# Attention scores on TensorE: the plain scores of each step move to the two heads that the turned scores of that step leave out

## Chip, cores and metric

One core of one Trainium2 chip. The metric is the device time of one execution in microseconds (us). The engines in question are TensorE (PE, with its weight loads PEld), VectorE (DVE), ScalarE (ACT), GpSimd (POOL) and the DMA queue of SyncE (SP).

## What is computed

The reference takes x of 16 x 512 x 128 in float32, normalises it, and adds to x a mixture-of-experts part and an attention part. The change touches the attention alone, which is

```
xn = layernorm(x); xa = layernorm of xn with gain and bias
q, k, v = xa @ Wq + bq, xa @ Wk + bk, xa @ Wv + bv      # 16 heads of 8 columns each
attn = q . k / sqrt(8)              for each batch entry and head: 512 x 512 scores
w = softmax(attn); y = w @ v
x + y + ffn(xn)
```

## The kernel before

The kernel runs in four blocks, one after the other: routing, the shared experts, the routed experts, and the attention block, in which the change lies and which begins about 480 us into the span. Only that block is told here.

**Units and steps.** The attention goes over 16 batch entries. Of each it takes the 16 heads in four *groups* (`g`) of four heads. A group has 16 *units*: four heads `j` by four blocks of 128 tokens. A unit `k` is head `j = k % 4` and block `n = k // 4`. Each unit's scores are computed twice. The *plain* scores (`scores`, L489) have 128 query tokens as rows and 512 keys as columns; VectorE takes their row maxima (`take_maxima`, L681), which become the shift of the softmax. The *turned* scores (`scores_turned`, L498) have 128 keys as rows and 512 queries as columns, with the shift already in them; ScalarE takes their exponential (L641), and the product with the values (`values`, L511) uses that. Plain scores run two groups ahead of the turned ones.

**Where a head lies in the array.** Each head's q and k stand as four terms of 8 rows, 32 partitions in all, so that a group's four heads fill the 128 partitions of `q_stack[:, g]` and `k_stack[:, g]`: head `j` has the partitions `32*j` to `32*j + 31`. A score matmul reads 32 partitions of each and is placed at `tile_position=(32*j, 0)`: it uses one quarter of the array's rows and all of its columns. `values` is placed the other way: all 128 rows and 32 columns per head, four heads beside one another, each in two passes (eight MATMUL rows in the trace for a step).

**TensorE's order** is written out in the program, and TensorE takes it strictly as written. Each group has eight steps `s`, and a step is:

```
scores_turned(b, g, 2 * s); scores_turned(b, g, 2 * s + 1)
scores(..., g2, 2 * s);     scores(..., g2, 2 * s + 1)      # g2 = (g + 2) % 4
values(...)                                                 # three steps behind
```

The turned units of an even step are heads 0 and 1, those of an odd step heads 2 and 3. Before the change the plain units of the same step are the same two heads. In addition there are, after `values`: at step 0 the turning of the 16 columns of maxima (`turn_maxima`, L520), which waits until VectorE has taken all maxima of the group before; at step 4 of groups 0 and 2 the turning of an output (`turn_output`, L462); and five preparations of later batch entries: "vt" at (group 0, step 6), "xa" at (1, 4), "q" at (2, 4), "k" at (3, 0), "v" at (3, 4) (L462 and L480 to L482).

**Rings and waits.** The plain scores go through four PSUM banks (`ps_s`): `s_free` lets use number `use` start when VectorE has freed use `use - 4` (semaphore `s_freed`). The maxima's turning and the output's turning take a bank of the same ring. The turned scores and the preparations go through three banks (`ps_t`), freed by ScalarE (`t_freed`). VectorE's order is fixed as well: the reduces in the order of the units, after unit 1 the shift (`make_shift`, L686), and after unit 9 of groups 0 and 2 the output (`finish_output`, L693 and L702). The shift goes by DMA into row 3 of each head's q rows, one group ahead of its use.

A lead-in fills the plain scores of the first two groups before batch entry 0, where nothing else is ready. The last two groups of the last batch entry have no plain scores.

Of the kernel before, what the change touches and what calls it, by code (L numbers as in the profile page):

```python
# [31 lines left out]
GROUP = 4  # L32
# [11 lines left out]
def hinted_loop(nc, eng, first, end):  # L44
    return nc.Fori(first, end, engines=OrderedEngineSet([eng.engine]), hint_back_edge=True)
# [60 lines left out]
def attention_block(nc, env):  # L106
# [13 lines left out]
    with ExitStack() as ctx:  # L120
# [76 lines left out]
        def fixed(v):  # L197
            return isinstance(v, int)

        def at_start(b, g=0):  # L200
            return fixed(b) and b == 0 and g == 0

        def at_end(b, g=3):
            return fixed(b) and b == B - 1 and g == GROUPS - 1
# [7 lines left out]
        def ahead(b, g):  # L212
            return not fixed(b) or b * GROUPS + g + 2 < G_ALL
# [19 lines left out]
        def prep_unit(kind, n):  # L233
            if fixed(n) and n < 2 and (kind, n) != ("vt", 1):
                at = n * len(LEAD_KINDS) + LEAD_KINDS.index(kind)
                return at, at % BANKS
            b = n - 1 if kind == "vt" else n - 2
            (g, s), = [at for at, name in EXTRA.items() if name == kind]
            off = t_off(b, g, 2 * s + 1) + 1
            return t_base(b) + off, t_bank(b, off)  # L240
# [13 lines left out]
        def s_use(b, par, kind, g, k=0):  # L254
            off = s_slots(b).index((kind, g, k))
            if fixed(b):
                at = (LEAD_S if b == 0 else LEAD_S - 1 + b * PER_S) + off
                return at, at % SLOTS_S
            return b * PER_S + (LEAD_S - 1 + off), (par * PER_S + LEAD_S - 1 + off) % SLOTS_S
# [3 lines left out]
        def out_use(b, par, g):  # L263
            return (LAST_OUT, LAST_OUT % SLOTS_S) if fixed(b) and b == B else s_use(b, par, "out", g)

        def batches(eng, body):

            body(0, 0)
            body(1, 1)
            with hinted_loop(nc, eng, 1, B // 2 - 1) as pair:  # L270
                body(pair * 2, 0)
                body(pair * 2 + 1, 1)
            body(B - 2, 0)
            body(B - 1, 1)
# [6 lines left out]
        def _(sp):  # L281
# [37 lines left out]
            def body(b, par):  # L319
                for g in range(GROUPS):  # L320
# [6 lines left out]
                    if has_next(b):  # L327
                        sp.wait_ge(t_filled, t_base(b) + (t_off(b, g, UNITS - 1) + 1))
                        load_stacks(b + 1, 1 - par, g)

            batches(sp, body)
            store_total(B - 1, (B - 1) % 2)
            for stored in total_stored:
# [4 lines left out]
        def _(pool):  # L338
# [90 lines left out]
            def body(b, par):  # L429
# [7 lines left out]
                if prepares(b):  # L437
                    split_xa(b + 2)
                    split_q(b + 2, par)
                    split_k(b + 2, par)  # L440

            batches(pool, body)
            take_picks(B - 1)
            gather(B - 1)
# [4 lines left out]
        def _(pe):  # L449
# [5 lines left out]
            def s_free(use):  # L455

                if not (fixed(use) and use < SLOTS_S):
                    pe.wait_ge(s_freed, use - (SLOTS_S - 1))
# [24 lines left out]

            def scores(use, at, g, k):

                n, j = k // GROUP, k % GROUP
                s_free(use)
                rows = slice(j * ROWS, (j + 1) * ROWS)
                pe.matmul(ps_s[:, at, :], q_stack[rows, g, n * P:(n + 1) * P], k_stack[rows, g, :],  # L489
                          start=True, stop=True, tile_position=(j * ROWS, 0)).then_inc(s_filled, 1)  # L490
# [56 lines left out]
            def body(b, par):  # L547
                for g in range(GROUPS):
# [6 lines left out]
                    for s in range(STEPS):  # L555
# [18 lines left out]
                        if kind:  # L574
                            prep(kind, b + (1 if kind == "vt" else 2))

            batches(pe, body)
            for s in range(PV_LAG):
                m, h = divmod(s - PV_LAG, 2)
# [76 lines left out]
        @block.vector  # L656
        def _(dve):
            dve.memset(ps_out[:, :], 0.0).then_inc(consts_ready, 1)
            dve.wait_ge(params_loaded, 16 * PARAM_DMAS)
            dve.tensor_copy(wp_hi[:, :, :], wp_raw[:, :, :]).then_inc(consts_ready, 1)  # L660
            dve.wait_ge(consts_ready, 2)
            dve.tensor_scalar(bq_scaled[:, :], vec[:, 2:3], SCALE, None, ALU.mult)
            dve.tensor_tensor(wp_lo[:, :, :], wp_raw[:, :, :], wp_hi[:, :, :].bitcast(F32),
                              ALU.subtract).then_inc(consts_ready, 1)

            dve.wait_ge(t_freed, prep_unit("xa", 0)[0] + 1)
            dve.tensor_copy(xaT_hi[:, :], xaT[:, :]).then_inc(xa_hi_ready, 1)
            dve.memset(v_one[:, :, :, :, 0:PAIR_ROWS], 0.0)
            dve.memset(v_one[:, :, :, :, 2 * PAIR_ROWS:3 * PAIR_ROWS], 0.0)
            dve.memset(v_one[:, :, :, :, 2 * PAIR_ROWS - 1:2 * PAIR_ROWS], 1.0)  # L670
            dve.wait_ge(t_freed, prep_unit("q", 0)[0] + 1)
            dve.tensor_copy(q_terms[:, 0, HI_SLOTS_Q[0]:HI_SLOTS_Q[1] + 1, :],
                            qT[:, :].rearrange("p (o t) -> p o t", o=1).broadcast_to([P, 2, T])).then_inc(hi_terms, 1)
            dve.wait_ge(t_freed, prep_unit("k", 0)[0] + 1)
            dve.tensor_copy(k_terms[:, 0, HI_SLOTS_K[0]:HI_SLOTS_K[1] + 1:2, :],
                            kT[:, :].rearrange("p (o t) -> p o t", o=1).broadcast_to([P, 2, T])).then_inc(hi_terms, 1)

            def take_maxima(use, at, par, k):
                dve.wait_ge(s_filled, use + 1)
                n, j = k // GROUP, k % GROUP  # L680
                dve.tensor_reduce(maxima[:, par, j * NB + n:j * NB + n + 1], ps_s[:, at, :], AX_X,  # L681
                                  ALU.max).then_inc(s_freed, 1)

            def make_shift(use, at, par):
                dve.wait_ge(s_filled, use + 1)
                dve.tensor_scalar(shift[:, par, :], ps_s[0:UNITS, at, 0:P], -1.0, None,  # L686
                                  ALU.mult).then_inc(s_freed, 1)

            def finish_output(use, at, n, g, par):

                dve.wait_ge(s_filled, use + 1)
                o = ps_s[:, at, :].rearrange("p (n j r) -> p n j r", n=NB, r=ROWS)
                dve.reciprocal(recip[:, :, :, :], o[:, :, :, DH:2 * PAIR_ROWS:PAIR_ROWS]).then_inc(recip_ready, 1)  # L693
                if not (fixed(n) and n < 2):

                    dve.wait_ge(total_step, (n - 1) * TOTAL)
                dve.wait_ge(recip_ready, n * 2 + (g // 2 + 1))
                for i in range(2):
                    dst = attn[:, par, :, (g + i) * GROUP * DH:(g + i + 1) * GROUP * DH].rearrange(
                        "p n (j d) -> p n j d", d=DH)  # L700
                    rb = recip[:, :, :, i:i + 1].broadcast_to([P, NB, GROUP, DH])
                    op = dve.tensor_tensor(dst, o[:, :, :, i * PAIR_ROWS:i * PAIR_ROWS + DH], rb, ALU.mult)  # L702
                op.then_inc(s_freed, 1)

            use = 0
            for G in range(2):
                for k in range(UNITS):
                    take_maxima(use, use % SLOTS_S, G, k)
                    use += 1
                    if (G, k) == (1, 1):  # L710
                        make_shift(use, use % SLOTS_S, 0)
                        use += 1

            def body(b, par):
                for g in range(GROUPS):
                    for k in range(UNITS):
                        if ahead(b, g):
                            take_maxima(*s_use(b, par, "unit", g, k), g % 2, k)
                        if k == 1 and not at_end(b, g):
                            make_shift(*s_use(b, par, "max", g), (g + 1) % 2)  # L720
                        if k == 9 and g == 2:
                            finish_output(*s_use(b, par, "out", g), b, 0, par)
                        if k == 9 and g == 0 and not at_start(b):
                            finish_output(*s_use(b, par, "out", g), b - 1, 2, 1 - par)

            batches(dve, body)
            dve.wait_ge(s_freed, LAST_OUT)
            finish_output(*out_use(B, 0, 0), B - 1, 2, (B - 1) % 2)
# [931 lines left out]
```

## Time and profile before

| | |
|---|---|
| runs | 1258.04 us median of 3 (1257.87 to 1258.41) |
| profiled execution | 1259.29 us, of which the span of its instructions is 1256.2 us |
| busy in the span | PE 90%, DVE 80%, ACT 70%, POOL 49% |
| granted TensorE clock, mean | 0.94 |

The profile comes from one execution. A row that groups instructions gives: line, engine, operation, output and inputs, count, busy time and mean length of one, and the idle time ahead of them with who ended it. The timeline merges instructions of one kind that follow one another: its second column is the time from the first one's start to the last one's end. The start of a MATMUL whose weights were not loaded ahead includes their loading.
### The profile page before, as it was taken

The numbers are of one execution on the slowest core, as the hardware profiler recorded it, in microseconds if no ns is written. First come the engines' busy times: TensorE is split into PE (matmuls) and PEld (weight loads), VectorE is DVE, ScalarE is ACT, GpSimd is POOL, SyncE is SP. The second block draws the span as 40 slices with busy tenths as digits, with TensorE's granted clock in tenths as the row PEclk, the third lists the DMA queues.
The fourth block names the chain that finished last, engine by engine and source line by source line (L and its number), as shares of the span: only waits on it lengthen the run. The fifth ranks groups of instructions, "written<-read, shape, count | busy, mean of one in ns | idle before, by whom it ended". The sixth has DMA issues, their size and how long they took to land.

```text
span 1256.2 us, 28256 instructions
## 1 busy us (share of the span) xinstructions
PE 1131.8 (90%) x8392; PEld 607.3 (48%) x8392; DVE 1007.3 (80%) x1914; ACT 882.1 (70%) x1624; POOL 615.7 (49%) x583
## 2 busy tenths in 40 slices
PE   3499996089999966999999999999999999999997
PEld 1277885067888853333444444444444444444332
DVE  6599975057887866669999999999999999999992
ACT  4455664067777741568888888888888888888887
POOL 4467777533333322235634644654653653563732
PEclk9799999589999985569999999999999999999999
DMA  7033633156666633113233323332333233323420
GB/s 223 26 103 122 206 126 115 42 155 177 177 186 183 185 95 67 26 36 77 65 67 84 67 58 78 68 69 65 76 72 66 65 76 68 68 67 68 94 51 28
DMA packets 111243, 117.66 MB, mean 94 GB/s; under 512 B 11600, under 2 KB 77520, under 8 KB 111184
## 3 DMA queue, kind: packets, MB, share of 16 engines
q1 hardware_dynamic: 102992, 100.14, 31.3%
q0 software_dynamic: 8192, 16.79, 4.4%
q8 instruction: 30, 0.49, 0.2%
q14 instruction: 29, 0.24, 0.1%
HBM read 47.68 MB, written 30.93 MB: 63 GB/s over the span
## 4 chain that ended last, share of the span: by engine, by line
PE 55%; issue 3%; ACT 2%; POOL 1%; DVE 1%; DMA 1%; POOLq 0%; ACTq 0%; SPq 0%; DVEq 0%
PE ps_out L511 21%; PE ps_t L498 17%; PE ps_s L489 9%; PE ps_t L462 2%; PE ps_s L462 1%; PE ps_t L480 1%; PE ps_s L520 1%; PE ps_t L481 1%; PE ps_t L482 1%; DVE maxima L681 1%; ACT oT L622 1%; ACT probs L641 1%; POOL routed L361 1%; DMA q_stack<-q_terms 0%; POOL xaT_lo L392 0%
## 5 line engine op out<-in xcount | busy, mean ns | idle before, releaser
L681 DVE TENSOR_REDUCE maxima<-ps_s 128x1 f32<-128x512 f32 x1024 | 641.1, 685 | 79.9 <-PE ps_s L489 75.8
L641 ACT ACTIVATE probs<-ps_t 128x512 f32<-128x512 f32 x1024 | 552.3, 596 | 93.4 <-PE ps_t L498 81.8
L511 PE MATMUL ps_out<-probs,v_one 128*18 128x256 f32 x4096 | 328.4, 394 | 8.1 <-ACT oT L622 4.7
L498 PE MATMUL ps_t<-q_stack,k_stack 32*128 32x512 f32 x1024 | 274.5, 505 | 1.4 <-ACT probs L641 1.4
L489 PE MATMUL ps_s<-k_stack,q_stack 32*128 32x512 f32 x1024 | 226.9, 414 | 7.4 <-DMA q_stack<-q_terms 6.1
L498 PEld LDWEIGHTS ps_t<-q_stack,k_stack 32*128 32x128 f32 x1024 | 107.9, 185 | 196.8 <-ACT probs L641 142.9
L1226 POOL DMA_INDIRECT slots_dram<-xn,slot_in x128 | 135.6, 1059 | 61.1 <-issue 41.2
L511 PEld LDWEIGHTS ps_out<-probs,v_one 128*18 128x18 f32 x4096 | 69.5, 96 | 186.1 <-ACT probs L641 113.3
L361 POOL DMA_INDIRECT routed<-routed_dram,slot_tile x128 | 123.4, 964 | 36.9 <-issue 34.7
L1421 POOL TENSOR_TENSOR t_w<-t_w_raw,t_w 128x768 fp32r<-128x768 f32 x39 | 72.2, 1851 | 130.8 <-ACT t_w L1517 130.8
L489 PEld LDWEIGHTS ps_s<-k_stack,q_stack 32*128 32x128 f32 x1024 | 119.9, 192 | 15.0 <-DVE maxima L681 7.0
L398 POOL TENSOR_TENSOR q_terms<-qT,ones 128x1024 fp32r<-128x1024 f32 x15 | 28.4, 1894 | 140.5 <-ACT qT L600 140.5
L1525 ACT ACTIVATE t_gate<-t_ps_h 128x512 f32<-128x512 f32 x78 | 47.1, 604 | 49.1 <-PE t_ps_h L1469 46.1
L389 POOL TENSOR_TENSOR xaT_hi<-xaT,ones 128x512 fp32r<-128x512 f32 x15 | 15.6, 1040 | 131.5 <-ACT xaT L596 131.5
L1565 DVE TENSOR_TENSOR t_x_lo<-t_ps_in,t_x_hi 128x512 fp32r<-128x512 f32 x39 | 27.0, 691 | 58.2 <-ACT t_x_hi L1510 58.2
L1583 DVE TENSOR_TENSOR t_p_lo<-t_prod,t_p_hi 128x512 fp32r<-128x512 f32 x78 | 62.7, 805 | 13.3 <-ACT t_p_hi L1532 13.3
L1525 ACT ACTIVATE s_gate<-s_ps_h 128x512 f32<-128x512 f32 x64 | 38.4, 599 | 47.9 <-PE s_ps_h L1469 46.9
L1467 PE MATMUL t_ps_h<-t_x_hi,t_w 128*128 128x512 f32 x156 | 62.9, 403 | 2.3 <-DVE t_x_lo L1565 2.3
L1576 DVE TENSOR_TENSOR t_prod<-t_ps_h,t_gate 128x512 f32<-128x512 f32 x78 | 53.4, 684 | 13.9 <-ACT t_gate L1525 8.2
L1441 PE MATMUL t_ps_in<-ident,t_xt 128*128 128x128 f32 x156 | 24.3, 280 | 43.6 <-DMA t_xt<-slots_dram 43.6
L1469 PE MATMUL t_ps_h<-t_x_hi,t_w 128*128 128x512 f32 x156 | 62.1, 398 | 0.0
L1468 PE MATMUL t_ps_h<-t_x_lo,t_w 128*128 128x512 f32 x156 | 61.6, 395 | 0.0
(172 smaller groups left out, 1690.6 us busy)
## 6 DMA issues: line engine op xcount, KB each, us to landing
k_stack<-k_terms SPq DMA_DIRECT2D x64, 256.0 KB, 3.7
q_stack<-q_terms SPq DMA_DIRECT2D x64, 256.0 KB, 4.1
t_w_raw<-experts_dram SPq DMA_DIRECT2D x39, 384.0 KB, 3.3
t_xt<-slots_dram SPq DMA_DIRECT2D x39, 256.0 KB, 3.8
routed_dram<-t_y_out SPq DMA_DIRECT2D x39, 256.0 KB, 3.4
xn<-x_dram SPq DMA_DIRECT2D x16, 256.0 KB, 5.3
s_xt<-xnT SPq DMA_DIRECT2D x16, 256.0 KB, 2.9
s_res<-x_dram SPq DMA_DIRECT2D x16, 256.0 KB, 3.1
```

What stands on the lines that cost most here:

```text
L361: pool.indirect_dma_start(routed[:, k, t, :], None, routed_dram, bass.IndirectOffsetOnAxis(ap=slot[:, k, t:t + 1], axis=0)).then_inc(gathe ...
L489: pe.matmul(ps_s[:, at, :], q_stack[rows, g, n * P:(n + 1) * P], k_stack[rows, g, :], start=True, stop=True, tile_position=(j * ROWS, 0)). ...
L498: pe.matmul(ps_t[:, t_bank(b, off), :], k_stack[rows, g, m * P:(m + 1) * P], q_stack[rows, g, :], start=True, stop=True, tile_position=(j ...
L511: mm = pe.matmul(ps_out[j * ROWS:j * ROWS + 2 * PAIR_ROWS, cols], v_one[:, par, m, g * GROUP + j, c0:c0 + 2 * PAIR_ROWS], probs[:, m, j, c ...
L641: act.activation(probs[:, m, j, :], ps_t[:, t_bank(b, off), :], ACT.Exp).then_inc(t_freed, 1)
L681: dve.tensor_reduce(maxima[:, par, j * NB + n:j * NB + n + 1], ps_s[:, at, :], AX_X, ALU.max).then_inc(s_freed, 1)
L1226: pool.indirect_dma_start(slots_dram, bass.IndirectOffsetOnAxis(ap=slots[k][:, t:t + 1], axis=0), xn[:, t, :], None).then_inc(scattered, 16)
L1421: pool.tensor_tensor(w[:, q % W_RING, 1], w_raw[:, q % 2], w[:, q % W_RING, 0].bitcast(F32), ALU.subtract).then_inc(w_lo_ready, 1)
L1467: pe.matmul(bank, w_hi, x_hi[:, q % 2, :], start=True, stop=False)
L1469: pe.matmul(bank, w_lo, x_hi[:, q % 2, :], start=False, stop=True).then_inc(ready, 1)
L1525: act.activation(gate[:, (q * U + u) % RING, :], ps_h1[:, u % 2, :], ACT.Silu).then_inc(gate_ready, 1)
L1583: dve.tensor_tensor(p_lo[:, r, :], prod[:, r, :], p_hi[:, r, :].bitcast(F32), ALU.subtract).then_inc(p_lo_ready, 1)
```

## The change

A helper `other_pair` turns the head index by two, and both the plain score matmul and the maximum of it use it. Unit `k` of the plain scores is now head `(k + 2) % 4` of block `k // 4`. In an even step the plain units are heads 2 and 3, in an odd step heads 0 and 1, while the turned units stay as they were. The matmul reads other partitions and stands at another `tile_position`; its bank, its place in TensorE's order and its waits are the same, and so are those of the reduce, which writes another column of `maxima`. The number and order of the instructions on every engine are those of before; the sixteen columns of maxima are complete at the same point.

```diff
+        def other_pair(k):
+            return (k + 2) % GROUP
+
...
             def scores(use, at, g, k):
 
-                n, j = k // GROUP, k % GROUP
+                n, j = k // GROUP, other_pair(k)
                 s_free(use)
                 rows = slice(j * ROWS, (j + 1) * ROWS)
                 pe.matmul(ps_s[:, at, :], q_stack[rows, g, n * P:(n + 1) * P], k_stack[rows, g, :],
...
             def take_maxima(use, at, par, k):
                 dve.wait_ge(s_filled, use + 1)
-                n, j = k // GROUP, k % GROUP
+                n, j = k // GROUP, other_pair(k)
                 dve.tensor_reduce(maxima[:, par, j * NB + n:j * NB + n + 1], ps_s[:, at, :], AX_X,
                                   ALU.max).then_inc(s_freed, 1)
```

## Rows read from the trace of the kernel before

**Rows 1.** Windows by stage: length, busy of PE, PEld, DVE, ACT, POOL, then PEclk, DMA

```profile
510.00:550.00 40.00, 40.00 (x221) 13.35 (x218) 23.77 (x39) 20.98 (x39) 2.31 (x2) 0.50 0.17 34
550.00:570.34 20.34, 20.34 (x170) 8.23 (x166) 16.51 (x29) 15.38 (x29) 11.92 (x14) 0.92 0.18 41
570.34:1167.64 597.30, 590.85 (x5374) 246.10 (x5370) 548.74 (x963) 496.88 (x924) 311.21 (x325) 1.00 0.32 70
1167.64:1210.00 42.36, 41.76 (x404) 15.60 (x401) 41.26 (x75) 36.02 (x68) 22.04 (x26) 1.00 0.37 85
```

**Rows 2.** Chain that ended last, by line, over 570.34 to 1167.64 us

```profile
by line: PE ps_out L511 38.0%; PE ps_t L498 30.8%; PE ps_s L489 15.2%; PE ps_t L462 2.6%; PE ps_s L462 2.6%; PE ps_t L480 2.0%; issue 1.8%; PE ps_s L520 1.8%; PE ps_t L482 1.5%; PE ps_t L481 1.5%; ACT oT L622 1.3%; ACT probs L641 0.9%; ACTq
```

**Rows 3.** Timeline, PE and PEld, one step: start us, length us, what

```profile
901.00 0.50 PE L498 MATMUL ps_t<-q_stack,k_stack 32*128 32x512 f32 x2
901.11 0.19 PEld L489 LDWEIGHTS ps_s<-k_stack,q_stack 32*128 32x128 f32 x2
901.33 0.40 PE L489 MATMUL ps_s<-k_stack,q_stack 32*128 32x512 f32 x2
...
901.66 0.63 PE L511 MATMUL ps_out<-probs,v_one 128*18 128x256 f32 x8
...
902.22 0.55 PE L498 MATMUL ps_t<-q_stack,k_stack 32*128 32x512 f32 x2
```

**Rows 4.** Groups by line over 570.34 to 1167.64 us, DVE and ACT

```profile
L681 DVE TENSOR_REDUCE maxima<-ps_s 128x1 f32<-128x512 f32 x833 | 522.6, 685 | 47.7 <-PE ps_s L489 43.7
L641 ACT ACTIVATE probs<-ps_t 128x512 f32<-128x512 f32 x833 | 449.6, 596 | 65.7 <-PE ps_t L498 59.2
```

**Rows 5.** Lead-in at half clock, timeline and line L489: four plain scores

```profile
482.47 0.80 PE L489 MATMUL ps_s<-k_stack,q_stack 32*128 32x512 f32 x4 [6.10 <-DMA q_stack<-q_terms]
...
L489 PE MATMUL ps_s<-k_stack,q_stack x4: 787/790/792, 482.5 to 482.5; 32*128 32x512 f32 x4
```

**Rows 6.** Timeline, DVE, batch entries 14 and 15

```profile
1200.96 0.27 DVE L686 TENSOR_SCALAR shift<-ps_s 16x128 fp32r<-16x128 f32 x1
1201.16 9.68 DVE L681 TENSOR_REDUCE maxima<-ps_s 128x1 f32<-128x512 f32 x16
1210.76 0.27 DVE L686 TENSOR_SCALAR shift<-ps_s 16x128 fp32r<-16x128 f32 x1
...
1216.20 0.35 DVE L693 RECIPROCAL recip<-ps_s 128x32 f32<-128x32 f32 x1
...
1217.06 4.86 DVE L681 TENSOR_REDUCE maxima<-ps_s 128x1 f32<-128x512 f32 x8
```

**Rows 7.** Timeline, ACT, eight exponentials that had their scores ready

```profile
507.64 4.03 ACT L641 ACTIVATE probs<-ps_t 128x512 f32<-128x512 f32 x8
```

**Rows 8.** Timeline, PE, the output's turning and the q preparation, group 2

```profile
919.77 0.66 PE L462 MATMUL ps_s<-ident,oT 128*128 128x128 f32 x4
...
921.06 0.49 PE L498 MATMUL ps_t<-q_stack,k_stack 32*128 32x512 f32 x2
```

**Rows 9.** Timeline, PE, turning of maxima: start of entry 0, of entry 1

```profile
506.20 0.28 PE L520 MATMUL ps_s<-ident,maxima 128*16 128x128 f32 x1
...
570.34 0.28 PE L520 MATMUL ps_s<-ident,maxima 128*16 128x128 f32 x1
```

**Rows 10.** Timeline, PE at half clock, one step, and the matmuls at the rise

```profile
538.33 0.79 PE L498 MATMUL ps_t<-q_stack,k_stack 32*128 32x512 f32 x2
538.92 0.63 PE L489 MATMUL ps_s<-k_stack,q_stack 32*128 32x512 f32 x2
539.48 1.06 PE L511 MATMUL ps_out<-probs,v_one 128*18 128x256 f32 x8
540.47 0.79 PE L498 MATMUL ps_t<-q_stack,k_stack 32*128 32x512 f32 x2
...
552.25 0.78 PE L480 MATMUL ps_t<-xaT_hi,wp_hi 128*128 128x512 f32 x1
...
553.57 0.50 PE L498 MATMUL ps_t<-q_stack,k_stack 32*128 32x512 f32 x2
```

## The prediction

> **What bounds the kernel now.** I read the windows by stage first [rows 1]. The attention block has one long even stretch, 570.34 to 1167.64 us: batch entries 1 to 13, 597.30 us, so 45.95 us for an entry (four groups of eight steps). There TensorE is busy for 590.85 of the 597.30 us, VectorE for 548.74 (92%), ScalarE for 496.88 (83%), and the granted clock is 1.00. Before it lies a second stage to keep apart: from 510 to 550 us TensorE is busy all of the time at a granted clock of 0.50 (1.2 GHz), and VectorE only 59% of it. Entry 0 takes 64.14 us from its first turning of maxima to that of entry 1 [rows 9]. The chain of the even stretch is TensorE's own: values 38.0%, turned scores 30.8%, plain scores 15.2%, and ScalarE about 2% [rows 2]. VectorE's reduces waited 43.7 us for the plain scores and ScalarE's exponentials 59.2 us for the turned ones [rows 4]. So TensorE is the bound, and VectorE stands close behind.
>
> Next, one step [rows 3]. The two turned matmuls take 0.50 us as a pair, and run beside one another: at half clock a pair takes 0.79 us [rows 10] and one score matmul 0.79 [rows 5]. The plain pair's weights load from 901.11, under the turned pair, but its matmuls start only at 901.33, 0.33 us after the turned ones. Values start 0.33 us later, and take 0.56 us until the next step at 902.22: a step is 1.22 us. Thirty-two steps are 39.0 us of the 45.95; the other 6.9 us are the turnings and preparations, and waits.
>
> **What the change does to a step.** The plain pair of a step now uses other array rows than the turned pair. Are four such matmuls run beside one another? The lead-in shows it: four plain scores of heads 0 to 3, issued together, take 0.80 us where each is 0.79 long [rows 5]. That was at half clock and for one kind of score, but the turned ones have the same shape, and the banks differ in both cases. I take it as it stands. A packed step then has one weight load ahead (0.11 us: 901.00 to 901.11) and, from the start of the streams to the values, the 0.33 us that stand now between plain scores and values: 0.44, and 0.56 for the values, 1.00 us instead of 1.22. Nothing is added and no order changes; no instruction of VectorE, ScalarE, GpSimd or a DMA queue moves. If TensorE were alone, 32 x 0.22 = 7.0 us would be saved in an entry, to 38.9 us.
>
> **What is late next.** VectorE. Where it has always its next scores, 16 reduces run without a pause, and from shift to shift a group takes 1210.76 - 1200.96 = 9.80 us [rows 6]. A group with an output adds 1217.06 - 1216.20 = 0.86 us. An entry is therefore 4 x 9.80 + 2 x 0.86 = 40.9 us for VectorE at the least. In steps: 9.60 / 8 = 1.20 us, against 1.00 for the packed TensorE. So TensorE is going to wait for a free bank in plain steps, at the second plain score, with the values, the next turned pair and so ScalarE behind it. ScalarE bears this: exponentials with scores at hand come every (4.03 - 0.60) / 7 = 0.49 us [rows 7], 0.98 for a step.
>
> The gain hangs on whether the turnings and preparations, which now lengthen the entry, fit into the 0.20 us per step that TensorE gains on VectorE. Four banks are what VectorE can live on. When the second plain score of a step gets its bank, VectorE has three reduces before it needs that result, 1.80 us, and four, 2.40 us, before it needs the first result of the next step. That next result comes after 0.44 + 0.56 + 0.50 = 1.50 us plus what stands between. So 0.9 us of other work passes without a pause of VectorE. The largest piece is the output's turning with the q preparation, 921.06 - 919.77 = 1.29 us [rows 8]; but in that place VectorE has its 0.86 us of output to do, and the excess is covered. Only around the other preparations, and where ScalarE's copy of the output holds up the values, can some tenths remain: I put 0.4 us for an entry. That is 41.3 us instead of 45.95: 4.65 us, times 13 entries, 60.5 us. The lower end of this term is no pause, 40.9, 65.7 us gained; the upper end is half of VectorE's present pauses kept: they are 43.7 / 13 = 3.4 us an entry, half of it 1.7, and 42.6 us gives 43.6 gained. I choose near the lower end because the count of banks says so.
>
> Entry 14 (1167.64 to 1210.00) has no preparations and takes 42.36 us with VectorE busy 41.26 [rows 1]; it can only come to 41.1, 1.3 us. The last groups have no plain scores, and everything ahead of 506 us is as before: zero. The lead-in's plain scores wait for the DMA and VectorE, and its order of heads makes no difference.
>
> **Entry 0.** A step at half clock takes 540.47 - 538.33 = 2.14 us: 0.59 to the plain scores, 0.56 to the values, 0.99 for them [rows 10]. Packed, it has its weight load (0.16, what 0.59 leaves above 512 columns at 1.2 GHz, 0.43), 0.56 and 0.99: 1.71 us, 0.43 less. Two ends. If the clock stays low until the place where it rose, at the q preparation of the third group (552.25 to 553.57), about 17 steps gain 0.43, which is 7 us, and the rest of the entry about 2: 9 us. If the clock rises soon after values have begun to be issued (511 us), the entry takes VectorE's 40.9 us, some 3 us for its slow start and 2 us more for the steps until the rise: 46 us instead of 64, 18 us gained. Before it rose TensorE had been busy without a pause for 40 us [rows 1], and what came new were the matmuls of the preparation, which use all rows and columns of the array, one behind the other. Packing too lays more of the array's work into a microsecond: a step's in 1.71 instead of 2.14 us. So I take the early rise, 18 us, and keep 9 for the range.
>
> **Sum.** 60.5 + 1.3 + 18 = 79.8 us. The profiled execution's span goes from 1256.2 to 1176.4 and its time from 1259.29 to 1179.5. The median of the runs is 1.25 us under the profiled execution: 1178 us.
>
> **The rivals.**
> *VectorE is the bound already.* In the step alone VectorE stands at 1.20 us against 1.22. If the turnings and preparations stop it as they do now, the step's gain is 32 x 0.02 = 0.6 us an entry, 8 us, and with 9 to 18 us from entry 0 the result is 1232 to 1241 us. For it: VectorE is 92% busy. Against it: it waited 43.7 us for plain scores, so these pauses are TensorE's, and four banks cover 0.9 us. The Trainium skill, TensorEngine Tiling (Array Packing), Performance Considerations, says that packing speeds up TensorE but not what empties PSUM; by that rule alone the even stretch would hardly move.
>
> *The clock falls: slower.* TensorE now waits about 0.2 us a step, and its streams lie on top of one another, so that within a step it works for less of the time. If the grant went to 0.50 in the even stretch, the step would be 1.71 us and an entry 32 x 1.71 = 54.7 us plus at least the 6.9 us of other work, 62, which is 16 us more than now. All 13 entries: 1258 - 18 + 208 = 1448 us. At 4.65 gained against 16 lost, with entry 0's 18 us, it turns slower when more than about 30% of the stretch is at half clock. Against it: the half-clock stage of before had TensorE busy 40.00 of 40.00 us [rows 1], so time with a matmul in flight did not raise the clock; and in the even stretch the same matmuls pass in less time than now, 41.3 instead of 45.95 us an entry. The Trainium skill, TensorE: Matmul & The Clock Gate, Part 1, says that the gate follows how busy the engine has been; read as time with a matmul in flight, it speaks for this rival.
>
> *No packing of turned with plain scores.* If the second pair waits for the first whatever its rows, nothing changes: 1258 us. For it: the plain pair has always stood behind the turned one in this trace, and no row shows the two kinds together. Against it: the lead-in's four.
>
> **How the numbers follow.** Main course 0.82 (with its own range 1171 to 1204: 65.7 + 2 + 20 gained at best, 43.6 + 1 + 9 at least); VectorE's bound as now 0.08; clock 0.05; no packing 0.05. For 8 in 10 I take 1168 to 1212, which holds the main course and a bit of what lies between it and the first rival. A difference of 0.2%, 2.5 us, is about what can be told from no change here. Faster: 0.82 + 0.08 = 0.90; same 0.05; slower 0.05.
>
> **What would show it.** In the profile of the changed kernel: the turned and plain pairs of a step start within some hundredths of a microsecond where a bank is free, and values 0.44 us later; the even stretch has about 41.3 us an entry, VectorE near 99% busy, its wait for plain scores down from 43.7 to some 5 us, and TensorE with waits for L681 of about 0.2 us a step; PEclk is 1.00 there, and already from about 516 us. Wrong would be: plain scores still 0.33 us behind the turned ones; VectorE's pauses at the preparations as long as now; reduces longer than 0.60 us each, as four banks are written at once while it reads; PEclk 0.50 in the even stretch.

## The result and the profile after

The changed kernel takes 1216.62 us (median of 4 runs, 1216.02 to 1217.63) against 1257.95 us beside it; the ratio is 0.9675 with a 95% interval of 0.9658 to 0.9691. It is faster by 41.3 us where 80 were forecast, and 4.6 us above the forecast's range. The profiled span is 1214.2 us instead of 1256.2. Every median here and below is that of the fast runs alone: two executions of e2 near 1293 us, one of e7 at 4578 us and one of the kernel before at 1292 us lie far above their like and are left out.

First the windows by stage, as in [rows 1]: entry 0, entry 1, entries 2 to 13, and entry 14, each from the first turning of its maxima to the next entry's.

```profile
504.46:549.46 45.00, 42.91 (x397) 16.80 (x394) 41.23 (x72) 39.06 (x74) 16.51 (x19) 0.92 0.23 47
549.46:592.23 42.77, 41.64 (x418) 16.92 (x414) 41.53 (x75) 37.62 (x72) 24.14 (x26) 1.00 0.35 76
592.23:1127.32 535.09, 528.18 (x4960) 233.40 (x4956) 499.95 (x889) 452.55 (x853) 286.92 (x301) 1.00 0.32 72
1127.32:1168.14 40.82, 39.27 (x405) 15.93 (x401) 40.46 (x75) 35.74 (x68) 22.44 (x26) 1.00 0.39 89
```

Entry 0 came from 64.14 to 45.00 us [rows 9], 19.1 us. Entries 1 to 13 came from 597.30 to 42.77 + 535.09 = 577.86 us, 19.4 us. Entry 14 came from 42.36 to 40.82 us. What is left of the 42.0 us, 2.0, is nearly all an attention block that began 1.7 us earlier. So the miss is in entries 1 to 13, and there is a mark in it: entry 1 takes 42.77 us, the twelve after it 535.09 / 12 = 44.59 us each, with the same work.

The timeline of TensorE at the start of entry 1, where the packed step is seen clean (start, length, what):

```profile
551.00 0.50 PE L501 MATMUL ps_t<-q_stack,k_stack 32*128 32x512 f32 x2
551.00 0.50 PE L492 MATMUL ps_s<-k_stack,q_stack 32*128 32x512 f32 x2
551.43 0.63 PE L514 MATMUL ps_out<-probs,v_one 128*18 128x256 f32 x8
551.99 0.69 PE L501 MATMUL ps_t<-q_stack,k_stack 32*128 32x512 f32 x2
552.18 0.50 PE L492 MATMUL ps_s<-k_stack,q_stack 32*128 32x512 f32 x2
553.25 0.63 PE L514 MATMUL ps_out<-probs,v_one 128*18 128x256 f32 x8 [0.56 <-ACT oT L625]
```

Turned and plain scores start together, values come 0.43 us later, the next step 0.99 us after the first: in [rows 3] that was 0.33, 0.66 and 1.22. The second step has the turned pair spread to 0.69 us: the second of the two started 0.19 us late. Its values stand 0.56 us for ScalarE's copy of the output.

Now one of the later entries: TensorE's weight loads in two steps of entry 7 and the start of a third.

```profile
826.62 0.18 PEld L501 LDWEIGHTS ps_t<-q_stack,k_stack 32*128 32x128 f32 x2
826.63 0.18 PEld L492 LDWEIGHTS ps_s<-k_stack,q_stack 32*128 32x128 f32 x2
827.06 0.14 PEld L514 LDWEIGHTS ps_out<-probs,v_one 128*18 128x18 f32 x8 [0.24 <-issue]
827.62 0.38 PEld L501 LDWEIGHTS ps_t<-q_stack,k_stack 32*128 32x128 f32 x2 [0.42 <-issue]
827.89 0.33 PEld L492 LDWEIGHTS ps_s<-k_stack,q_stack 32*128 32x128 f32 x2
828.46 0.13 PEld L514 LDWEIGHTS ps_out<-probs,v_one 128*18 128x18 f32 x8 [0.24 <-ACT probs L644]
829.02 0.18 PEld L501 LDWEIGHTS ps_t<-q_stack,k_stack 32*128 32x128 f32 x2 [0.42 <-ACT probs L644]
```

The first step is as good as in entry 1 (values after 0.43 us). In the second the turned pair is late by 0.20 us again, and then the two plain loads no longer start together, the pair lasting 0.33 us where it lasts 0.18 in the first step: the step is 829.02 - 827.62 = 1.40 us. Between these loads stand register operations of TensorE's sequencer, which the profile lists under the line of `s_free`, over entries 2 to 13:

```profile
L461 PEldq ALU_OP  x730: 32/32/32, 593.6 to 1125.0; - x183
```

They compute the value that a wait asks for: entries 0, 1, 14 and 15 are written out with constants, entries 2 to 13 are a loop, where it depends on the loop's register. Another 813 stand under the line of `t_free` (L456), for the turned scores and the preparations. The groups by line over entries 1 to 13 answer to [rows 4]:

```profile
L684 DVE TENSOR_REDUCE maxima<-ps_s 128x1 f32<-128x512 f32 x833 | 516.2, 679 | 35.5 <-PE ps_s L492 29.5
L644 ACT ACTIVATE probs<-ps_t 128x512 f32<-128x512 f32 x833 | 442.4, 598 | 48.5 <-PE ps_t L501 47.2
```

VectorE still waits 29.5 us for plain scores (43.7 before); the forecast had 5.

### The profile page after: what moved, and what is told of

Same layout as the page of the kernel before. It is cut to its first block, busy times and chain, and to the rows that moved or that the text cites. A ratio compares the mean times of both kernels' runs of the same rounds, so it can differ in the third digit from the quotient of the medians.

```text
span 1214.2 us, 28256 instructions
## 1 busy us (share of the span) xinstructions
PE 1087.2 (90%) x8392; PEld 605.4 (50%) x8392; DVE 998.2 (82%) x1914; ACT 873.5 (72%) x1624; POOL 615.0 (51%) x583
## 4 chain that ended last, share of the span: by engine, by line
PE 49%; DVE 4%; issue 3%; ACT 3%; POOL 2%; DMA 1%; POOLq 0%; ACTq 0%; SPq 0%; DVEq 0%
PE ps_out L514 20%; PE ps_t L501 19%; PE ps_s L492 4%; DVE maxima L684 3%; ACT probs L644 2%; PE ps_t L465 1%; PE ps_s L465 1%; PE ps_t L483 1%; PE ps_s L523 1%; PE ps_t L485 1%; ACT oT L625 1%; PE ps_t L484 1%; POOL routed L364 1%; DMA q_stack<-q_terms 0%; POOL xaT_lo L395 0%
## 5 line engine op out<-in xcount | busy, mean ns | idle before, releaser
L684 DVE TENSOR_REDUCE maxima<-ps_s 128x1 f32<-128x512 f32 x1024 | 633.2, 679 | 50.0 <-PE ps_s L492 43.5
L644 ACT ACTIVATE probs<-ps_t 128x512 f32<-128x512 f32 x1024 | 543.4, 598 | 61.9 <-PE ps_t L501 57.9
L514 PE MATMUL ps_out<-probs,v_one 128*18 128x256 f32 x4096 | 321.9, 387 | 11.1 <-ACT oT L625 8.0
L501 PE MATMUL ps_t<-q_stack,k_stack 32*128 32x512 f32 x1024 | 308.4, 497 | 1.5 <-ACT probs L644 1.4
L492 PE MATMUL ps_s<-k_stack,q_stack 32*128 32x512 f32 x1024 | 293.8, 504 | 7.4 <-DMA q_stack<-q_terms 6.1
L501 PEld LDWEIGHTS ps_t<-q_stack,k_stack 32*128 32x128 f32 x1024 | 132.4, 182 | 204.7 <-ACT probs L644 85.2
L492 PEld LDWEIGHTS ps_s<-k_stack,q_stack 32*128 32x128 f32 x1024 | 128.6, 185 | 16.5 <-DVE maxima L684 8.2
L1586 DVE TENSOR_TENSOR t_p_lo<-t_prod,t_p_hi 128x512 fp32r<-128x512 f32 x78 | 63.0, 809 | 13.3 <-ACT t_p_hi L1535 13.3
L1520 ACT ACTIVATE t_w<-t_w_raw 128x768 fp32r<-128x768 f32 x39 | 32.7, 837 | 41.2 <-DMA t_w_raw<-experts_dram 41.2
```

Of the source, the lines that this page charges most:

```text
L501: pe.matmul(ps_t[:, t_bank(b, off), :], k_stack[rows, g, m * P:(m + 1) * P], q_stack[rows, g, :], start=True, stop=True, tile_position=(j ...
L514: mm = pe.matmul(ps_out[j * ROWS:j * ROWS + 2 * PAIR_ROWS, cols], v_one[:, par, m, g * GROUP + j, c0:c0 + 2 * PAIR_ROWS], probs[:, m, j, c ...
L644: act.activation(probs[:, m, j, :], ps_t[:, t_bank(b, off), :], ACT.Exp).then_inc(t_freed, 1)
L1586: dve.tensor_tensor(p_lo[:, r, :], prod[:, r, :], p_hi[:, r, :].bitcast(F32), ALU.subtract).then_inc(p_lo_ready, 1)
```

## The experiments

**Written-out waits.** The program of TensorE alone is written out for all entries, in the changed kernel (e1) and in the kernel before (e2); the other engines keep their loops.

```diff
+        def written_out(body):
+            for b in range(B):
+                body(b, b % 2)
...
-            batches(pe, body)
+            written_out(body)
```

> The changed kernel with TensorE's program of the attention written out for all 16 batch entries, so that its waits are constants instead of register values; the other engines keep their loops. Theory A (in the loop TensorE now computes the awaited values of its waits late, 80 and 112 ns ahead of the plain scores in every second step): the loop's entries come from 44.56 us to the 42.77 us that the written-out entry 1 takes, times 12 entries: 21 us less, about 1196 us, and plain weight loads follow the turned ones at 3 to 4 ns. Theory B (what slows the later entries against entry 1 is other work, GpSimd's or DMA's, that only runs from entry 2 on): within 3 us of 1216.6.

> The kernel before, with TensorE's attention program written out in the same way. Theory A: there the computing was hidden under the plain pair's wait for the array rows, so nothing or up to 3 us is gained, about 1255 to 1258 us. If the computing cost the same before, about 20 us less, 1238 us, and the change's own gain would not have been hurt by it.

e1: 1196.85 us, ratio 0.9509 (0.9493 to 0.9525). e2: 1260.9 us, ratio 1.0024 (1.0012 to 1.0037). Entries 2 to 13 of e1; then entry 0 and entries 2 to 13 of e2:

```profile
595.14:1109.58 514.44, 500.82 (x4961) 202.44 (x4957) 497.35 (x889) 451.81 (x854) 286.97 (x300) 1.00 0.34 76
```

```profile
505.93:574.46 68.53, 68.03 (x396) 24.70 (x394) 43.01 (x72) 39.95 (x73) 16.85 (x20) 0.57 0.15 32
620.21:1173.89 553.68, 545.54 (x4960) 215.33 (x4957) 506.12 (x889) 458.51 (x853) 286.88 (x300) 1.00 0.32 70
```

e1's entries take 514.44 / 12 = 42.87 us, what entry 1 takes, and 19.8 us are gained in all. In e2 they take 46.14, not less than the 45.96 of before. So the same computing costs 1.72 us an entry in the packed kernel and nothing in the old one, where the plain pair started 0.33 us behind the turned one anyway. Theory B, that other work slows the later entries, is out: GpSimd is as busy in both. e2 was to gain nothing or up to 3 us, and is 2 us slower. In its profiled execution, one of the longer ones, 4.4 us of that are in entry 0 (68.53 us at 0.57 of the clock): the q preparation passed at half clock, and the clock rose only at the k preparation, 11 us later, as the values show. Whether the other executions of e2 did the same is not known.

```profile
554.22 1.06 PE L515 MATMUL ps_out<-probs,v_one 128*18 128x256 f32 x8
...
564.37 0.63 PE L515 MATMUL ps_out<-probs,v_one 128*18 128x256 f32 x8
```

The rest of what e1 still lacks can be seen in its own steps (timeline of TensorE with one of its weight loads, group 3 of an entry):

```profile
720.27 0.84 PE L505 MATMUL ps_t<-q_stack,k_stack 32*128 32x512 f32 x2
720.61 0.18 PEld L505 LDWEIGHTS ps_t<-q_stack,k_stack 32*128 32x128 f32 x1 [0.16 <-ACT probs L648]
720.62 0.49 PE L496 MATMUL ps_s<-k_stack,q_stack 32*128 32x512 f32 x2
721.04 0.63 PE L518 MATMUL ps_out<-probs,v_one 128*18 128x256 f32 x8
721.60 0.50 PE L505 MATMUL ps_t<-q_stack,k_stack 32*128 32x512 f32 x2
...
722.59 0.68 PE L505 MATMUL ps_t<-q_stack,k_stack 32*128 32x512 f32 x2
722.77 0.49 PE L496 MATMUL ps_s<-k_stack,q_stack 32*128 32x512 f32 x2
723.20 0.63 PE L518 MATMUL ps_out<-probs,v_one 128*18 128x256 f32 x8
723.76 0.28 PE L527 MATMUL ps_s<-ident,maxima 128*16 128x128 f32 x1
```

The plain loads are together now, but the steps are 1.33, 0.99 and 1.17 us, 1.16 on the mean: the second turned matmul of the first and third is 0.34 and 0.18 us late. There are three banks for turned scores, so it waits for the exponential of the first unit of the step before. That of the unit begun at 721.60 ran from 722.12 to 722.72, and the late matmul loaded its weights at 722.77: the way round takes 1.17 us, longer than a step of 0.99. In the first step ScalarE was later still, as it had just emptied the v preparation.

**Packing in one part of the program.** `scores` and `take_maxima` use the other pair only in entry 0 (e3), or only from entry 1 on (e4):

```diff
+        def packs(b):
+            return fixed(b) and b == 0        # e3; e4: not (fixed(b) and b == 0)
...
-                                scores(*s_use(b, par, "unit", g, k), g2, k)
+                                scores(*s_use(b, par, "unit", g, k), g2, k, packs(b))
```

> Plain scores on the other two heads in batch entry 0 alone; entries 1 to 15 as in the kernel before. Theory: entry 0 goes from 64 to 45 us since the clock is granted at 2.4 GHz about 36 us earlier, and stays so: about 19 us less than before, 1239 us. Rival: the clock is held high only by the packing of later entries, and falls again: near 1256 us or more.

> Plain scores on the other two heads from entry 1 on; entry 0 as in the kernel before. Theory: entry 0 keeps its 64 us with half clock, the rest gains what it gained in the changed kernel (13 entries at about 1.5 us, 2 us more in entry 1, 2 to 3 in the last two): about 22 to 23 us less than before, 1235 us; e3's and e4's gains add up to the whole 41 us.

e3: 1239.67 us, ratio 0.9850 (0.9833 to 0.9866). e4: 1237.21 us, ratio 0.9831 (0.9815 to 0.9848). Against 1258.96 us beside them that is 19.3 and 21.8 us, together 41.0, as much as the whole change. e3's entry 0 and its entries 2 to 13:

```profile
507.64:552.58 44.94, 43.45 (x397) 17.33 (x393) 41.39 (x72) 39.03 (x74) 16.44 (x19) 0.90 0.23 48
598.35:1150.39 552.04, 546.11 (x4961) 228.72 (x4957) 506.82 (x889) 458.48 (x853) 286.97 (x300) 1.00 0.31 69
```

The clock that packing brought early in entry 0 is kept afterwards without any packing, as it was after the later rise of before. e3 came as expected; e4 was expected at 1235 us and is 2 us above.

**ScalarE's share.** From e1 on: exponentials of half the columns (e5), and the copy of an output cut to a quarter of its columns (e9); e10 is e5's edit on the kernel before, with its loops.

```diff
-                        act.activation(probs[:, m, j, :], ps_t[:, t_bank(b, off), :], ACT.Exp).then_inc(t_freed, 1)
+                        wide = T if at_start(b, g) else HALF
+                        act.activation(probs[:, m, j, 0:wide], ps_t[:, t_bank(b, off), 0:wide], ACT.Exp).then_inc(t_freed, 1)
```

```diff
-                act.activation(oT[:, :], ps_out[:, :], ACT.Copy).then_inc(oT_ready, 1)
+                wide = T if fixed(b) and b == 0 and g == 0 else HALF // 2
+                act.activation(oT[:, 0:wide], ps_out[:, 0:wide], ACT.Copy).then_inc(oT_ready, 1)
```

> As e1, but after the first group ScalarE takes the exponential of only the first 256 of each unit's 512 columns; the other half of probs keeps old values, so part of the computation is left out and only its time counts. Nothing else changes. Theory C (the second turned matmul of every other step waits 0.18 to 0.34 us for one of the three banks that ScalarE frees, 115 ns a step on average, and the values wait 0.6 us for the output's copy twice an entry; so TensorE never builds up the lead that the forecast took for granted): these waits nearly vanish, and an entry comes from 42.87 to VectorE's 41 us, 1197 - 15 x 1.7 = 1171 us, a little more from the last groups, which ScalarE bounds: 1166 to 1172. Theory D (the pauses of VectorE come from the preparations' length alone, whatever ScalarE does): above 1190 us.

> As e1, but after the first one ScalarE's copy of an output takes only 128 of its 512 columns; the rest of oT keeps old values, so part of the output is left out and only the time counts. It tells the two waits for ScalarE apart. If the values' 0.6 us wait for that copy (twice an entry) is what TensorE lacks: up to 0.8 us an entry, 42.1 us, 1185 us. If the banks of the turned scores are: an entry stays within 0.3 us of 42.87, 1193 to 1197 us.

> The kernel before with the exponentials of 256 of 512 columns after the first group, as in e5 (part of the computation is left out). Theory C: there TensorE's serial scores are the bound, ScalarE's waits are small (30 ns a step) and lie partly under them, so little is gained: 0.3 to 1.2 us an entry, 1240 to 1254 us, against the 23 us that the same edit gave to the packed kernel.

e5: 1173.89 us, ratio 0.9322 (0.9302 to 0.9342). e9: 1186.97 us, 0.9426 (0.9410 to 0.9442). e10: 1242.51 us, 0.9864 (0.9847 to 0.9882). Entries 2 to 13 of the three, in that order:

```profile
591.63:1087.35 495.72, 482.43 (x4956) 187.50 (x4957) 489.50 (x889) 298.31 (x853) 286.78 (x301) 1.00 0.35 78
```

```profile
592.29:1099.80 507.51, 501.60 (x4961) 202.81 (x4957) 494.69 (x889) 444.26 (x854) 286.89 (x300) 1.00 0.35 77
```

```profile
615.34:1154.38 539.04, 535.76 (x4961) 208.26 (x4957) 501.85 (x889) 299.51 (x853) 286.61 (x301) 1.00 0.32 71
```

With the exponentials shortened an entry takes 495.72 / 12 = 41.31 us, VectorE is busy for 98.7% of it, and VectorE's wait for plain scores is all but gone (the second row is TensorE's values, and their wait for the copy):

```profile
L689 DVE TENSOR_REDUCE maxima<-ps_s 128x1 f32<-128x512 f32 x769 | 466.7, 676 | 5.4 <-PE ps_s L496 3.1
L518 PE MATMUL ps_out<-probs,v_one 128*18 128x256 f32 x3072 | 240.8, 385 | 9.7 <-ACT oT L629 9.7
```

That is the entry that was forecast, and it took two kinds of wait away from TensorE to get it, the computed ones and those that the length of the exponentials makes; theory D is out, since the preparations are as long as before. The total of 1173.89 us lies 2 us above the expected span of times. Shorter exponentials are worth 42.87 - 41.31 = 1.56 us an entry, and by e9 a shorter copy, alone, 42.87 - 42.29 = 0.58. The two don't add up to a whole: e5 left the copy its length, and TensorE's values still waited 9.7 us for it over the twelve entries, against 13.6 in e1. e10 came inside its range, but near its far end: 44.92 us an entry against 45.96. Shorter exponentials gave 1.0 us an entry before already, and 1.6 in the packed kernel, so "little" was too weak a word for it.

**Other orders and rings.** e6 puts the plain pair of a step ahead of the turned pair, on e1. e7 moves a PSUM bank from the plain ring to the turned one, with three engines written out, and e8 is its control. e11 keeps the changed kernel's loops and puts one computed wait ahead of a plain pair instead of two. e12 is e8 with ScalarE's copy one unit earlier.

```diff
-BANKS = 3
+BANKS = 4
...
-    SLOTS_S = 4
+    SLOTS_S = 3
```

```diff
                         if ahead(b, g):
+                            use, _ = s_use(b, par, "unit", g, 2 * s + 1)
+                            pe.wait_ge(s_freed, use - (SLOTS_S - 1))
                             for k in (2 * s, 2 * s + 1):
-                                scores(*s_use(b, par, "unit", g, k), g2, k)
+                                scores(*s_use(b, par, "unit", g, k), g2, k, waits=False)
```

```diff
-                        if k == 5 and g == 2:
+                        if k == 4 and g == 2:
...
-                        if k == 5 and g == 0 and not at_start(b):
+                        if k == 4 and g == 0 and not at_start(b):
```

> As e1, with the two plain scores of a step ahead of its two turned ones in TensorE's order. Theory C: the wait for ScalarE's bank then delays only the values, and VectorE gets its scores 0.2 to 0.3 us earlier in every other step; TensorE's step stays as long. VectorE pauses less behind the preparations: an entry of 42.2 to 42.6 us, 5 to 10 us less than e1, 1187 to 1192 us. Theory D: as e1, 1197 us.

> The changed kernel with four banks for the turned scores and three for the plain ones instead of three and four, and the attention programs of TensorE, ScalarE and VectorE written out, as these ring sizes need. Theory C: the second turned matmul no longer waits (under 20 ns a step), which is worth 3.7 us of TensorE's time in an entry; but VectorE has one bank less to live on, 0.6 us, so behind a preparation it pauses more. Both together 42.0 to 43.5 us an entry, 1184 to 1206 us. If the plain ring matters more than the turned one: slower than e8 by 10 us or more.

> The control for e7: three engines' attention programs written out, rings as in the changed kernel. Expected as e1, 1194 to 1200 us, since ScalarE and VectorE have few waits with computed values that come late; a gain of over 5 us would say that they have the same trouble as TensorE.

> The changed kernel with its loops, and one computed wait ahead of the two plain scores of a step (for the second one's bank) instead of one each. Theory A: one of the two late computations, 112 ns in every second step, goes: 32 x 0.05 = 1.6 us an entry at most, 43.0 to 43.9 us against 44.56, 1197 to 1209 us. If the second wait's computing was hidden, or if holding the first plain score back costs as much: 1216 us.

> As e8 (three engines written out), with ScalarE's copy of an output after unit 4 instead of unit 5 of its group. The values of step 3 then wait some 0.3 us less, twice an entry, but unit 5's exponential comes half a microsecond later and its bank with it. If the copy's wait counts more: 42.0 us an entry, 1186 us. If the banks count more: 42.6 us or more, 1194 us or up.

| | us | ratio to before (95%) | entries 2 to 13, each |
|---|---|---|---|
| e6 plain first | 1196.51 | 0.9505 (0.9484 to 0.9527) | 42.89 |
| e7 four turned banks | 1235.69 | 0.9816 (0.9787 to 0.9845) | 45.36 |
| e8 all written out | 1194.16 | 0.9481 (0.9462 to 0.9500) | 42.59 |
| e11 one wait per pair | 1204.38 | 0.9563 (0.9547 to 0.9579) | 43.48 |
| e12 copy earlier | 1193.41 | 0.9481 (0.9462 to 0.9499) | 42.44 |

e6 missed: no gain over e1's 1196.85, which is what theory D had said of it, though e5 rules that theory out. Nor did the edit bring VectorE its scores sooner: over 592 to 1110 us its wait for them is 18.9 us, where e1 has 13.3. So e6 doesn't show what sooner scores would be worth; why the wait grew is not shown.

```profile
L688 DVE TENSOR_REDUCE maxima<-ps_s 128x1 f32<-128x512 f32 x774 | 474.7, 679 | 19.6 <-PE ps_s L496 18.9
```

e7 lies outside its range, at 41.5 us more than e8; the other course named for it, that the plain ring matters more, is what came. Its weight loads show why (PEld, two steps):

```profile
801.20 0.18 PEld L504 LDWEIGHTS ps_t<-q_stack,k_stack 32*128 32x128 f32 x2 [0.42 <-ACT probs L647]
801.21 0.39 PEld L495 LDWEIGHTS ps_s<-k_stack,q_stack 32*128 32x128 f32 x2
801.84 0.13 PEld L517 LDWEIGHTS ps_out<-probs,v_one 128*18 128x18 f32 x8 [0.24 <-ACT probs L647]
802.39 0.18 PEld L504 LDWEIGHTS ps_t<-q_stack,k_stack 32*128 32x128 f32 x2 [0.42 <-issue]
```

The turned pair is together in each step, so the fourth bank did what it was for; but now the second plain load is 0.21 us late: the plain scores have three banks, and VectorE has not freed one. The wait has only changed its ring, and VectorE's reserve is shorter. e11 confirms e1 from the other side: one of the two computed waits less, and the loop's entry falls from 44.59 to 43.48 us, 12.2 us in all. It still lies 0.61 us above e1's 42.87; it keeps the other computed waits, but that these are the difference is not shown. e8, the control, came as expected. e12 gains 0.8 us over e8, less than the runs scatter, so it doesn't tell copy and banks apart. The fastest versions that still compute everything are e8 and e12.

## Why the prediction was wrong, step by step

**What bounds the kernel: right.** TensorE was the bound, VectorE close behind. In a step seen clean the serial plain pair was worth what was said, 0.23 us where 0.22 was forecast.

**The packed step: right.** 1.00 us was forecast, 0.99 measured, and four score matmuls of both kinds do run beside one another. The times to the values (0.43 us) and for them (0.56) came so too. At half clock 1.71 us was forecast; the steps at 510.43 and 512.14 us are 1.71 apart:

```profile
510.43 0.79 PE L501 MATMUL ps_t<-q_stack,k_stack 32*128 32x512 f32 x2
510.43 0.79 PE L492 MATMUL ps_s<-k_stack,q_stack 32*128 32x512 f32 x2
511.15 1.06 PE L514 MATMUL ps_out<-probs,v_one 128*18 128x256 f32 x8
512.14 0.79 PE L501 MATMUL ps_t<-q_stack,k_stack 32*128 32x512 f32 x2
...
514.44 0.63 PE L514 MATMUL ps_out<-probs,v_one 128*18 128x256 f32 x8
```

**Entry 0: right.** 18 us forecast for an early rise of the clock, 19.1 measured, and e3 shows that it is this entry's packing. The values at 514.44 us already take 0.63 us, the length of full clock; 516 was said. One reason weighed in the forecast does not hold here: the rise came ahead of the first preparation (515.00 us), and in e2 the clock stayed at half through the q preparation. That the early end was the one to choose was a judgement, not worked out. The Trainium skill, TensorE: Matmul & The Clock Gate, Part 1, ties the clock to how busy the engine has been. Read as time with a matmul in flight, that does not fit this case: TensorE was busy for 40.00 of 40.00 us at half clock before the change [rows 1].

**VectorE's floor: right, but not reached.** 40.9 us an entry; e5 comes to 41.31 with VectorE 98.7% busy, and entry 14, without preparations, takes 40.82 where the forecast had 41.1 as its least. The Trainium skill, TensorEngine Tiling (Array Packing), Performance Considerations, says that packing speeds up TensorE but not the emptying of PSUM, which can become the next bound. e5 agrees; the changed kernel itself, with VectorE at 499.95 of 535.09 us, 93%, was still short of it.

**"So 0.9 us of other work passes without a pause of VectorE. [...] I put 0.4 us for an entry": this step failed.** An entry lies 3.7 us above VectorE's floor in entries 2 to 13 (44.59 against 40.9), and 1.9 in entry 1; the reduces' own wait for plain scores is 29.5 / 13 = 2.3 us an entry. The reckoning of four banks holds for a TensorE that comes to every preparation with its full lead. It gains that lead at 0.20 us a step if all its steps are 1.00 us, and they are not. It lost it in two ways, by e1 and e5:

- 1.72 us an entry: computed values of waits. The forecast counted no cost for them; none showed before, and e2 finds none there. It failed to ask what the 0.33 us between the turned and the plain pair had been covering.
- 1.56 us: the length of ScalarE's exponentials, and with it TensorE's waits for their banks. ScalarE was checked for its rate (0.98 us for two against a step of 1.20), and not for the way round: matmul, exponential, free bank, which a packed step of 1.00 us is shorter than. The output's copy is the other such wait. It was named in the forecast as "some tenths", and had 0.25 us in the trace of before; with the steps ahead of it shorter it is 0.56 in entry 1, and in e1 13.6 us over 24 copies, 0.57 each; e9 puts 0.58 us an entry on it alone. How much of the 1.56 is the three banks was not isolated, as e7 had to take the bank from VectorE.

With both taken away the entry is 41.31 us, where 41.3 was forecast. The sum's first term was 60.5 us and measured 19.4.

**The rivals.** The first one, VectorE as bound already, named a time of 1232 to 1241 us; the result lies between it and the main course, for neither's reason. The upper end of the term, half of the present pauses kept, was of the right kind but too small: VectorE kept 29.5 of 43.7 us of its wait for plain scores, 68%. The clock did not fall (1.00), and the packing took place. The best end of the main course adds up to 87.7 us gained, 1170 us and not 1171, which changes nothing here.

## What to carry to other kernels

When a wait is shortened, list what ran in its shade on the same engine: here a sequencer's arithmetic for the waits of a loop, free before, cost 20 us, as much as the whole gain that was left in entries 1 to 13. Check the next engine not only for its rate but for the whole way round a ring of buffers against the new, shorter step. And where a loop has peeled iterations, compare their times with the loop's own: it shows such costs at a glance.

## What the hardware showed that was not expected

- Waits on values that TensorE computes in a loop spread weight loads that otherwise start within 0.01 us of one another: the pair at 827.89 us lasts 0.33 us, where the one at 826.63 lasts 0.18. Over twelve entries they cost 20 us of 1217, and one wait fewer per step gave back 12.2.
- Which matmuls run beside one another can decide the granted clock of a stage: in e3 the packing of one entry, 45 of 1239 us, brought 19.3 us. With the unpacked order the clock had stayed at half for some 44 us of uninterrupted work; packed, it rose after three steps with values, at about 514 us, and stayed for the unpacked rest of e3. Why it rose is not shown.
